# Attention plus int8 FFN on one core per batch row: x read once for the quantisation, a two-block weight ring, 256 KB pieces per half slot, and attention stores issued by GpSimd

## The edit

- Quantising: four buffers of x instead of two hold a whole token tile, so each piece is loaded and normalised once, then rounded in place. A tile takes 24 half slots instead of 16: eight loads of 256 KB (half slots 4 to 7 and 12 to 15), four normalisations, four roundings. The last tile is rounded in half slots 380 to 386.
- Weights: the ring holds two blocks instead of three. GpSimd walks through half slots (released by the scores of each) and loads the four pieces of the next block in the first four of every eight, so no half slot issues more than one piece of a weight block or of x, and the FFN's first weights and tokens come two pieces per half slot.
- The store of attention item n is issued by GpSimd in half slot n+4 instead of by SyncE.
- VectorE evicts tile tt-5 instead of tile tt-3 after the statistics of tile tt in the first stage.
- In the last group the order of the kinds within a slot group is k, q, q, v.
- Among the first FFN slots GpSimd moves the strips before the late loads of quantised tokens.

```diff
@@ -30,8 +30,11 @@
 N_SLOTS = FFN0 + NB * NT
 N_ITEMS = 512
 LAST_TC = (0, 3, 1, 2)
-Q_STEP0 = 6
-N_STEPS = 8 * NT
+LAST_KINDS = (0, 2, 3, 1)
+Q_PERIOD = 24
+Q_LOAD = (4, 5, 6, 7, 12, 13, 14, 15)
+Q_NORM = (7, 9, 15, 17)
+Q_ROUND = (20, 22, 24, 26)
 F_POOL = 18
 FFN_ORDER = ([(0, t) for t in range(8)] + [(1, t) for t in range(8)]
              + [(1, t) for t in range(8, 16)] + [(0, t) for t in range(8, 16)]
@@ -42,7 +45,7 @@
 
 def slot_of(g, kind, tc):
     if g == NG - 1:
-        return 16 * (g - 1) + 4 * tc + kind
+        return 16 * (g - 1) + 4 * tc + LAST_KINDS.index(kind)
     if kind == 3:
         return 16 * (g - 1) + 12 + LAST_TC.index(tc)
     return 16 * (g - 1) + 4 * kind + tc
@@ -51,7 +54,7 @@
 def slot_info(S):
     g, s = S // 16 + 1, S % 16
     if g == NG - 1:
-        return g, s % 4, s // 4
+        return g, LAST_KINDS[s % 4], s // 4
     if s >= 12:
         return g, 3, LAST_TC[s - 12]
     return g, s // 4, s % 4
@@ -63,9 +66,9 @@
     b = 4 * (g - 1) + kind
     if b == 0:
         return 4
-    if g == NG - 1 and kind == 3:
-        return 3
-    return (b - 1) % 3
+    if g == NG - 1 and kind >= 2:
+        return kind
+    return (b - 1) % 2
 
 
 def w_use(g, kind):
@@ -79,6 +82,11 @@
     head, j = r // 16, r % 16
     qt = j // 2 if j % 2 == 0 else 15 - j // 2
     return g, head, qt
+
+
+def q_at(hs, h):
+
+    return [(t, c) for t in range(NT) for c in range(len(hs)) if Q_PERIOD * t + hs[c] == h]
 
 
 def x_slot(i):
@@ -146,12 +154,12 @@
 
     A0 = R0 + 1376
     W = at("W", [128, 5, NK, 128], BF16, A0)
-    A1 = A0 + 3 * 8192
-    xp = [at(f"xp{i}", [128, 1024], F32, A1 + 4096 * i) for i in range(2)]
-    qb = [at(f"qb{i}", [128, 1024], BF16, A1 + 8192 + 2048 * i) for i in range(2)]
-    qt_sb = [at(f"qt{i}", [128, 8, 128], BF16, A1 + 12288 + 2048 * i) for i in range(2)]
-    qX = [at(f"qX{i}", [128, T], BF16, A1 + 8192 + 4096 * i) for i in range(2)]
-    A2 = A1 + 16384
+    A1 = A0 + 2 * 8192
+    xp = [at(f"xp{i}", [128, 1024], F32, A1 + 4096 * i) for i in range(4)]
+    qb = [at(f"qb{i}", [128, 1024], BF16, A1 + 16384 + 2048 * i) for i in range(2)]
+    qt_sb = [at(f"qt{i}", [128, 8, 128], BF16, A1 + 20480 + 2048 * i) for i in range(2)]
+    qX = [at(f"qX{i}", [128, T], BF16, A1 + 16384 + 4096 * i) for i in range(2)]
+    A2 = A1 + 24576
     kT1 = at("kT1", [128, T], BF16, A2)
     v1 = at("v1", [128, NT, 128], BF16, A2 + 4096)
     p_big = at("p_big", [128, 2048], BF16, A2 + 8192)
...
@@ -227,7 +235,7 @@
         o_done = semaphore("o")
         at_sto = [semaphore(f"at_sto{i}") for i in range(3)]
         bv_ld = [semaphore(f"bv_ld{i}") for i in range(2)]
-        xp_ld = [semaphore(f"xp_ld{i}") for i in range(2)]
+        xp_ld = [semaphore(f"xp_ld{i}") for i in range(4)]
         pn_done = semaphore("pn")
         p1_done = semaphore("p1")
         am_done = semaphore("am")
@@ -318,13 +326,6 @@
                 sp.dma_start(out=bvt[g % 2][:],
                              in_=bv_rep[:, g * 128:(g + 1) * 128]).then_inc(bv_ld[g % 2], 16)
 
-            def store_at(n):
-                g, head, qt = item(n)
-                h = g + 16 * head
-                sp.wait_ge(o_done, n + 1)
-                sp.dma_start(out=s_at[qt * 128:(qt + 1) * 128, h * 128:(h + 1) * 128],
-                             in_=at_st[n % 3][:]).then_inc(at_sto[n % 3], 16)
-
             def transpose_p(n):
                 g, head, qt = item(n)
                 nl = (qt + 1) * 128
@@ -378,17 +379,12 @@
             for n in range(N_ITEMS):
                 if n + 2 < N_ITEMS:
                     transpose_p(n + 2)
-                store_at(n)
                 if n % 32 == 31 and n // 32 + 2 < NG:
                     load_bv(n // 32 + 2)
-
-                step = (n + 3) // 2 - 1 - Q_STEP0
-                if 0 <= step < N_STEPS and step % 8 >= 4:
-                    m = 4 * (step // 8) + step % 8 - 4
-                    if n % 2 == 1:
-                        transpose_xq(m)
-                    else:
-                        store_xq(m)
+                for t, c in q_at(Q_ROUND, n):
+                    store_xq(4 * t + c)
+                for t, c in q_at(Q_ROUND, n + 2):
+                    transpose_xq(4 * t + c)
                 if n == 477:
                     load_ws(0)
                 if n == 480:
@@ -423,36 +419,35 @@
                                  x_pc[x_slot(i)][:], nmean[:, tt:tt + 1], rstd[:, tt:tt + 1],
                                  ALU.add, ALU.mult).then_inc(np_done, 1)
 
-            def load_xp(step):
-                t, r = step // 8, step % 8
-                c = r % 4
-                if step >= 2:
-                    u = step - 2
-                    if u % 8 < 4:
-                        gp.wait_ge(p1_done, 4 * (u // 8) + u % 8 + 1)
-                    else:
-                        gp.wait_ge(qb_done, 4 * (u // 8) + u % 8 - 3)
-                gp.dma_start(out=xp[step % 2][:],
-                             in_=x[t * 128:(t + 1) * 128, c * 1024:(c + 1) * 1024]
-                             ).then_inc(xp_ld[step % 2], 16)
-
-            def quant_step(step):
-                t, r = step // 8, step % 8
-                buf = xp[step % 2]
-                gp.wait_ge(xp_ld[step % 2], 16 * (step // 2 + 1))
-                gp.tensor_scalar(buf[:], buf[:], nmean[:, t:t + 1], rstd[:, t:t + 1],
+            def store_at(n):
+                g, head, qt = item(n)
+                h = g + 16 * head
+                gp.wait_ge(o_done, n + 1)
+                gp.dma_start(out=s_at[qt * 128:(qt + 1) * 128, h * 128:(h + 1) * 128],
+                             in_=at_st[n % 3][:]).then_inc(at_sto[n % 3], 16)
+
+            def load_xp(t, i):
+                c = i // 2
+                if t >= 1:
+                    gp.wait_ge(qb_done, 4 * (t - 1) + c + 1)
+                gp.dma_start(out=xp[c][:, i % 2 * 512:(i % 2 + 1) * 512],
+                             in_=x[t * 128:(t + 1) * 128, i * 512:(i + 1) * 512]
+                             ).then_inc(xp_ld[c], 16)
+
+            def norm_xp(t, c):
+                gp.wait_ge(xp_ld[c], 32 * (t + 1))
+                gp.tensor_scalar(xp[c][:], xp[c][:], nmean[:, t:t + 1], rstd[:, t:t + 1],
                                  ALU.add, ALU.mult).then_inc(pn_done, 1)
-                if r < 4:
-                    return
-                m = 4 * t + r - 4
-                gp.wait_ge(pn_done, step + 1)
+
+            def round_xp(t, c):
+                m = 4 * t + c
                 gp.wait_ge(inv_done, t + 1)
-                gp.tensor_scalar(buf[:], buf[:], inv_all[:, t:t + 1], MAGIC,
+                gp.tensor_scalar(xp[c][:], xp[c][:], inv_all[:, t:t + 1], MAGIC,
                                  ALU.mult, ALU.add).then_inc(pq_done, 1)
                 gp.wait_ge(pq_done, m + 1)
                 if m >= 2:
                     gp.wait_ge(qt_ld, 16 * (m - 1))
-                gp.tensor_scalar(qb[m % 2][:], buf[:], -MAGIC, 1.0,
+                gp.tensor_scalar(qb[m % 2][:], xp[c][:], -MAGIC, 1.0,
                                  ALU.add, ALU.mult).then_inc(qb_done, 1)
 
             def load_wf(nb, j, c):
@@ -487,43 +482,54 @@
             for c in range(4):
                 load_w(1, 0, c)
             gp.wait_ge(tile_done, NT)
-            for c in range(4):
-                load_w(1, 1, c)
-            for S in range(FFN0):
-                if S >= 1:
-                    gp.wait_ge(pj_done, S)
-                b = S // 4 + 2
-                if b < 58:
-                    load_w(b // 4 + 1, b % 4, S % 4)
-                if S == 224:
-                    for c in range(4):
-                        load_w(NG - 1, 2, c)
-                if 212 <= S < 216:
-                    load_w(NG - 1, 3, S - 212)
-                step = S - Q_STEP0
-                if step == -1:
-                    load_xp(0)
-                if 0 <= step < N_STEPS:
-                    if step + 1 < N_STEPS:
-                        load_xp(step + 1)
-                    quant_step(step)
-                if 228 <= S < 232:
-                    for c in range(4):
-                        load_wf(0, S - 228, c)
-                if S == 232:
-                    gp.wait_ge(xq_st[0], 16 * 32)
-                    gp.wait_ge(xq_st[1], 16 * 32)
-                if 232 <= S < 240:
-                    for c in range(4):
-                        load_xq(S - 232, c)
+            for h in range(2 * FFN0):
+                gp.wait_ge(sc_done, h + 1)
+                if h >= 4:
+                    store_at(h - 4)
+                b = h // 8 + 1
+                if b < 58 and h % 8 < 4:
+                    if b >= 3:
+                        gp.wait_ge(pj_done, 4 * (b - 1))
+                    load_w(b // 4 + 1, b % 4, h % 8)
+                if h == 400:
+                    gp.wait_ge(qb_done, 4 * NT)
+                if 400 <= h < 416 and h % 8 >= 4:
+                    load_w(NG - 1, 2 + (h - 400) // 8, h % 8 - 4)
+                for t, i in q_at(Q_LOAD, h):
```

(54 more changed lines are left out.)

## The program it belongs to

```python
xn = _layernorm(x)                                   # per token, no gain or bias, x is (8, 2048, 4096) f32
# attention: 32 query heads, 16 key/value heads, head size 128, causal
q, k, v = xn @ Wq.T + bq, xn @ Wk.T + bk, xn @ Wv.T + bv
scores = einsum('bgkqd,bkld->bgkql', q, k) / sqrt(32), masked causally
attn = softmax(scores) @ v                           # back to (T, 4096)
# int8 FFN on the same xn
x_scales = max(abs(xn), -1) / 127
x_int8 = clip(round(xn / x_scales), -128, 127)
y = (einsum('mk,nk->mn', x_int8, w_int8) * matmul_out_scale).astype(f16)
ffn = y * weight_scale * x_scales.astype(f16)
out = x + attn + ffn
```

## Baseline

| what | value |
|---|---|
| time, three runs (us) | 3536.2, 3616.1, 3511.9; median 3536.2 |
| profiled execution (us) | 3519.1, its span 3517.5 |
| granted TensorE clock, mean by core | 0.979 to 0.986 |
| PE busy | 3271.4 us (93%) |
| PE weight loads | 1926.7 us (55%) |
| DVE busy | 1769.9 us (50%) |
| ACT busy | 818.8 us (23%) |
| POOL busy | 669.0 us (19%) |
| DMA moved | 536.5 MB, mean 153 GB/s |

### One profiled run, no edit

How to read it: one execution, slowest core, us unless ns; L and a number is a source line. 1 busy time by engine, 2 the same in 40 slices (tenths; PEclk the granted TensorE clock), 3 DMA queues, 4 the chain that set the end, 5 groups by cost and what they waited for, 6 DMA issues and landing times.

```text
span 3517.5 us, 72304 instructions; the slowest of 8 cores (3476.4 to 3517.5 us)
## 1 busy us (share of the span) xinstructions
PE 3271.4 (93%) x25728; PEld 1926.7 (55%) x25728; DVE 1769.9 (50%) x3459; ACT 818.8 (23%) x1650; POOL 669.0 (19%) x923
## 2 busy tenths in 40 slices
PE   4999889888999999899999999999979899999999
PEld 4975546464646465655656656565534344444444
DVE  3755545554555555555555555555456344344434
ACT  3642222222222222223233333333222000000000
POOL 2213323332333333330000000001221200000000
PEclk9999999999999999999999999999999999999999
DMA  8579999999999999998777767787997655345533
GB/s 222 182 124 172 159 157 167 175 161 158 167 176 173 183 174 172 168 180 116 108 111 108 107 105 110 112 118 139 185 200 149 188 176 165 131 148 167 165 116 106
DMA packets 876157, 536.48 MB, mean 153 GB/s; under 512 B 675488, under 2 KB 743072, under 8 KB 875808
## 3 DMA queue, kind: packets, MB, share of 16 engines
q1 hardware_dynamic: 792640, 333.12, 49.2%
q0 software_dynamic: 83168, 198.75, 29.1%
HBM read 338.72 MB, written 83.89 MB: 120 GB/s over the span
## 4 chain that ended last, share of the span: by engine, by line
PE 62%; DMA 22%; SPq 9%; DVE 3%; issue 3%; ACT 1%; POOL 1%; DVEq 0%; ACTq 0%; POOLq 0%
PE pj_ps L614 23%; PE pj_ps L609 21%; DMA pt_big<-p_big 11%; PE pj_ps L605 6%; DMA qt<-qb 5%; PE o_ps L658 5%; PE s_ps L637 4%; SPq L338 3%; DMA pt_sm<-p_sm 3%; SPq L341 3%; DVE ngm L837 1%; PE o_ps L574 1%; DMA out<-xst 1%; PE pj_ps L574 1%; SPq L348 1%
## 5 line engine op out<-in xcount | busy, mean ns | idle before, releaser
L609 PE MATMUL pj_ps<-xT,W 128*128 128x512 bf16 x5760 | 1320.1, 383 | 0.0
L609 PEld LDWEIGHTS pj_ps<-xT,W 128*128 128x128 bf16 x5760 | 564.7, 99 | 653.9 <-issue 26.6
L837 DVE TENSOR_REDUCE ngm<-s_ps 128x1 f32<-128x128 f32 (+15 forms) x512 | 661.2, 1291 | 54.5 <-DVE s_ps L835 2.5
L861 DVE SCALAR_TENSOR_TENSOR at_st<-o_ps,rcp,bvt 128x128 f32<-128x128 f32 x512 | 179.2, 350 | 765.0 <-PE o_ps L658 755.8
L744 ACT ACTIVATE p_big<-s_ps,ngm 128x1024 bf16<-128x1024 f32 (+7 forms) x256 | 189.5, 740 | 1195.6 <-DVE ngm L837 748.5
L605 PEld LDWEIGHTS pj_ps<-W,xT 128*128 128x128 bf16 x7680 | 446.2, 99 | 19.7 <-issue 1.6
L605 PE MATMUL pj_ps<-W,xT 128*128 128x128 bf16 x7680 | 456.7, 221 | 0.0
L614 PE MATMUL pj_ps<-xT 128*128 128x512 bf16 x2048 | 455.7, 383 | 0.0
L416 POOL DMA_DIRECT2D W<-wqkv x256 | 140.4, 554 | 1646.0 <-PE pj_ps L609 1124.2
L614 PEld LDWEIGHTS pj_ps<-xT 128*128 128x128 bf16 x2048 | 201.9, 99 | 243.4 <-issue 10.2
L658 PE MATMUL o_ps<-v,pt_big 128*128 128x128 bf16 x3200 | 236.1, 220 | 105.2 <-DMA pt_big<-p_big 103.5
(11 more groups left out here) (71 smaller groups left out, 2139.3 us busy)
## 6 DMA issues: line engine op xcount, KB each, us to landing
W<-wqkv POOLq DMA_DIRECT2D x256, 256.0 KB, 5.1
xp<-x POOLq DMA_DIRECT2D x128, 512.0 KB, 7.0
x_pc<-x SPq DMA_DIRECT2D x64, 512.0 KB, 8.2
s_at<-at_st SPq DMA_DIRECT2D x512, 64.0 KB, 3.4
xT<-wf POOLq DMA_DIRECT2D x128, 256.0 KB, 5.0
xst<-x SPq DMA_DIRECT2D x110, 256.0 KB, 2.7
ast<-s_at SPq DMA_DIRECT2D x110, 256.0 KB, 3.2
out<-xst SPq DMA_DIRECT2D x110, 256.0 KB, 2.0
```

Of the source, the lines that this page charges most:

```text
L609: ins = pe.matmul(ps[:], W[:, w, k, :], xT[:, 4 * tc:4 * tc + 4, k, :], start=(k == 0), stop=(k == NK - 1))
L837: v.reduce_max(ngm[:, n % 4:n % 4 + 1], s_ps[:, base:base + nl], AXX, negate=True).then_inc(mx_done, 1)
L861: v.scalar_tensor_tensor(at_st[n % 3][:], o_ps[n % 2][:, 0:128], rcp[:, n % 4:n % 4 + 1], bvt[g % 2][:], ALU.mult, ALU.add).then_inc(o_don ...
```

## Timing with the edit

The edit saved 3.3% of the run time.

The kernel takes 3428.3 us by median of four executions (3403.3 to 3468.4), against 3529.9 us before. The ratio is 0.967, with a 95% interval of 0.959 to 0.976: 3.3% faster.

A forecast was written before the change was run, and what follows sets the result against it. TensorE was taken to bound the kernel, only its idle time recoverable: 75 us won while quantising plus perhaps 5 us elsewhere, 80 us less than about 3,520 us, giving 3,440 us, range 3,385 to 3,510 us.

The forecast's parts named there:

- TensorE bounds the kernel, and quantising costs it idle time through late transposed probabilities.: While GpSimd quantises, TensorE idles about 19 us per 200; waits for transposed probabilities, 103.5 and 35.7 us, carry it.
- 120 us of idle before, 45 left, 75 won.: Quantising's 128 slots cost some 120 us idle; about 45 us stay, 2 to 3% of 1,800 us; 75 us won.
- The DMA share falls from about 1.0 to 0.87, and the waits with it.: Over about 200 slots, each carries 6.6 + 0.9 + 0.3 us of transfer, a DMA share near 0.87.
- The spread loads of the FFN's first weights and the later evictions give 5 us more.: At the FFN's first weights, TensorE now busy only 184.0 of 200 us, and in the first stage: maybe 5 us more.
- GpSimd has idle time for 512 more issues, off the path.: GpSimd's idle time takes 512 more issues, and the two-block ring has four half slots to land in; both off the path.
- The strongest way to slower: stores queue behind the pieces and the output buffers come back late.: Stores queue behind GpSimd's 256 KB pieces, 0.4 us lost in most of 512 half slots: 3,610 us; chance of slower 0.06.

## Review

### Why the prediction was right, and which of its steps were not

**The main cause of the gain is that the loads of the quantisation no longer come in bursts beside the weights: with x read once, as after the change, but its pieces put beside weight pieces again, the whole gain was gone (3629 us).** A slot is a quarter of a projection block with two attention items, about 9 us; a half slot has one item. Before, GpSimd issued a 256 KB weight piece and a 512 KB piece of x within a microsecond, once per slot, at the moment when SyncE transposes the probabilities by DMA. The trace of before shows one such place (core 5; start us, us, engine, line, operation, and the idle time before with what ended it):

```profile
906.82 2.02 SPq L335 DMA_TRANSPOSE pt_sm<-p_sm  x1
...
907.66 0.58 POOL L416 DMA_DIRECT2D W<-wqkv  x1 [3.72 <-PE pj_ps L609]
...
908.25 0.54 POOL L435 DMA_DIRECT2D xp<-x  x1
...
914.52 0.33 PE L658 MATMUL o_ps<-v,pt_sm 128*128 128x128 bf16 x3 [1.98 <-DMA pt_sm<-p_sm]
```

The transpose starts at 906.8 us, 768 KB follow, and TensorE gets it at 914.5 us, after 2 us of idle. Over the window from 400 to 1400 us, the median time from issue to landing of the transpose of the upper probabilities of the long rows was 7.1 us before and is 3.4 us after (min/median/max, before and then after, both core 5):

```profile
DMA to landing us min/median/max: 2.3/7.1/12.4
```

```profile
DMA to landing us min/median/max: 2.3/3.4/7.6
```

The proof is in the runs. (Loss means here: the intervals between consecutive attention outputs on VectorE, less the shortest interval of the same place in the groups without quantising, summed over items 8 to 419; on core 5.)

- Before the change the loss was 199 us, after it 33 us.
- x read once, in the slots of the kernel after, but its pieces put beside weight pieces again: 3629 us, more than before the change, loss 235 us.
- x read twice in the kernel after, the second reads set apart: 3467 us, loss 95 us. The same bytes with four doubled half slots in a row: 3582 us, loss 180 us.
- Only the second read cut from the kernel before: 3429 us, loss 108 us, and 88 us of it stood in the half slots that still had the bursts.

Halving the bytes helps too, in company with the placing: some 60 us where the loads are set apart (95 to 33), 91 us in the kernel before (199 to 108), where cutting the second read also took half of the bursts away, and nothing where the pieces are bunched.

Point by point:

1. *TensorE bounds the kernel, and quantising costs it idle time through late transposed probabilities.* Right. That wait fell from 139 us to 17 on core 5 (the slowest core before), and is 37 us on the slowest core after.
2. *120 us of idle before, 45 left, 75 won.* Right in direction, too small: nine groups of 16 slots, the stage of quantising before, took 1464 us before and 1294 after on core 5, so 170 us were won. The idle before was sized well: 132 us. Two terms were mis-sized. The idle left was 15 us in those groups, not some 45 over 200 slots. And only idle time was counted, though the prediction itself read a clock of 0.95 in one window: the same matmuls were busy 1332 us before and 1279 after, so 53 of the 170 us came from busy time, at a mean granted clock of 0.97 before and 1.00 after. In windows of 200 us the clock was 0.95 to 1.00 before, where TensorE was idle 15 to 24 us, and 1.00 after, where it was idle 1 to 5 us; it is no sharp relation, as one window before had 17.2 us of idle at 1.00. A mean of 0.95 lies between the two levels, 2.4 GHz for most of the window and 1.2 GHz for the rest. The Trainium skill, TensorE: Matmul & The Clock Gate, Part 1, says that the default is the throttled level and that activity of TensorE releases it; by that rule fewer waits bring the clock back, and the trace agrees: 0.97 with 132 us of idle in the stage, 1.00 with 15.
3. *The DMA share falls from about 1.0 to 0.87, and the waits with it.* This step failed as a mechanism. The share fell to 0.86 to 0.93, but it is not what the waits follow: with quantising packed into 16 half slots per token tile instead of 24, the kernel ran at 1.01 and 1.06 with 6 us of idle per 200, while with the pieces of x bunched beside weight pieces it ran at 0.79 and 0.82 with 17 and 25 us of idle. The average share does not tell how long a transpose waits; what was issued in its half slot and the few before it does. That the forecast came out is in part luck: the change lowers both the share and the bursts.
4. *The spread loads of the FFN's first weights and the later evictions give 5 us more.* Wrong. The last group of projections gained 8 us on core 5 (nothing on core 7), but the first 15 FFN slots went from 171 to 207 us, and the first stage gained nothing (first group at 216 us on core 5 in both, 8 us later on cores 0 and 7).
5. *GpSimd has idle time for 512 more issues, off the path.* True while quantising: with the store back on SyncE a group took 144.2 us against 143.8. False at the start of the FFN: there GpSimd waits in program order for VectorE's eviction before it may store and load strips that VectorE itself needs, a ring of 16 to 21 us a turn in its slowest stretch (core 7), where a slot took 11.6 us before. With the store back on SyncE the first 15 FFN slots took 167 us and the whole kernel 3364 us, about 45 us less. The prediction counted GpSimd's busy time and not the order of its waits.
6. *The strongest way to slower: stores queue behind the pieces and the output buffers come back late.* It did not happen: the store landed in 2.9 us by median, against 3.4 before. The Trainium skill, DMA: Bandwidth & Descriptors, section "Issuing engines are not separate DMA queues", says that transfers of all issuing engines interleave on the same 16 DMA engines. The trace agrees: transposes issued by SyncE were held up by GpSimd's loads, and moving the store between the two engines changed the mean of the quantising groups by less than a microsecond (144.2 and 143.8 us).

The two misses of size partly cancelled: 95 us more were won in the quantising slots than forecast, and outside them 29 us were lost where 5 were to be won. So 80 us were forecast, 141 were measured on core 5, and 105 between the slowest cores of the two profiled executions (3517.5 and 3412.5 us). The time of 3,440 us was forecast for the whole kernel, and 3403 and 3414 us were measured; that the misses had opposite signs is luck.

What stays open: which of weight and x pieces the transposes wait behind; whether 768 KB within a microsecond or the sum over some four half slots (about 18 us) sets the wait, as the bunched runs raise both; and why the packed schedule costs 25 us.

### What to carry to other kernels

Look at what is issued just before and beside a short transfer that the bounding engine waits for, over microseconds to some 20 us, not at the mean share of the DMA engines: the same bytes in equal steps cost 33 us of loss here, bunched beside the weights 235 us. When an engine with idle time gets one more duty, follow its program order through every stage: a wait put ahead of other duties can close a ring with the engine it waits for. And sum a stage from its pace (time per group), which holds the clock, not from idle time alone.

### What the runs showed of the hardware

A DMA transpose issued amid other transfers can not only land late, it can also hold the issuing queue: with x read twice and four doubled half slots in a row, one transpose held SyncE's queue for 7.9 us at its issue, where 1.3 us is the median of the same transpose in the kernel after, and the next issue of that queue came only behind it. And with quantising packed into fewer slots TensorE was idle 6 us of 200 at a DMA share of 1.06, with the pieces bunched 25 us at 0.82.
